# Workspace FFN: two batches in flight between residual sum and product, x reloaded once summed, output summed in a ring of four

### Which function is being tuned?

```python
ws = broadcast(workspace)                       # 16 slots x 512 per batch
for _ in range(2):
    logits = rms(x, norm_pre_w) @ compete_w.T + compete_b
    vals, idx = top_k(swapaxes(logits, 1, 2), 4)
    wgt = softmax(vals)
    wx = x @ write_w.T + write_b
    written = einsum('bsk,bskd->bsd', wgt, gather(wx, idx))
    ws = rms(ws + written, norm_post_w)
    q, kk, vv = x @ wq.T + bq, ws @ wk.T + bk, ws @ wv.T + bv
    att = softmax(q . kk * scale)               # per head, over the 16 slots
    x_b = (att @ vv) @ out_proj_w.T + out_proj_b
    x = rms(x + x_b, norm_post_w)               # rms(v, w) = v * rsqrt(mean(v*v) + eps) * w
```

### Which lines change?

The list of VectorE is put in another order, so that the residual sum of a batch stands ahead of the product of the batch before it, and `residual(b)` waits for product b-2 (its row of y is free) and no longer for b-1. SyncE reloads X once the residual sum has read it, and GpSimd writes its sum into the row of x_first, of which there are now four; the store leaves from there. The loads of X count on two semaphores, one for each half of the eight batches, and the moments of the next group are taken in two halves. The transposes of the attention weights (`turn_att`) and ScalarE's copies of them (`copy_att`) are put apart into their halves. Two constants of the setup share memory with other tiles to make room.

```diff
-        x_first, out_sb = sb("x_first", [128, 2, C]), sb("out_sb", [128, 2, C])
+        x_first, out_sb = sb("x_first", [128, 4, C]), sb("out_sb", [128, 2, C])
+        out_b_row, out_b_part = y[:, 0, :], junk2[0:96, :]
...
-                    load_first(0)
-                    load_first(1)
+                        held.wait_ge(out_stored[b % 4], u.eight() * 32 + (b // 4 * 16 + 16))
+                        sp.dma_start(x_first[:, b % 4, :], x[u.eight() * NB + b]).then_inc(x_first_loaded[b % 4], 16)
+                    def store(b):
+                        held.wait_ge(out_ready, u.eight() * NB + (b + 3))
+                        sp.dma_start(x_out[u.eight() * NB + b], x_first[:, b % 4, :]).then_inc(out_stored[b % 4], 16)
+                    for b in range(4):
+                        load_first(b)
                     for b in range(NB):
-                        held.wait_ge(out_ready, u.eight() * NB + (b + 1))
-                        sp.dma_start(x_out[u.eight() * NB + b], out_sb[:, b % 2, :]).then_inc(out_stored[b % 2], 16)
-                        if b + 2 < NB:
-                            load_first(b + 2)
                         if not isinstance(u.q, int):
-                            sp.dma_start(X[i][:, b, :], x[(u.eight() + 2) * NB + b]).then_inc(x_loaded[i], 16)
+                            held.wait_ge(y_done, u.n() * NB + (b + 1))
+                            sp.dma_start(X[i][:, b, :], x[(u.eight() + 2) * NB + b]).then_inc(x_loaded[i][b // 4], 16)
+                        if b >= 1:
+                            store(b - 1)
+                        if 3 <= b < NB - 1:
+                            load_first(b + 1)
+                    store(NB - 1)
...
-                pool.tensor_tensor(out_sb[:, b % 2, :], out_sb[:, b % 2, :], x_first[:, b % 2, :], ALU.add).then_inc(out_ready, 1)
-                held.wait_ge(out_ready, m + 1)
+                pool.tensor_tensor(x_first[:, b % 4, :], out_sb[:, b % 2, :], x_first[:, b % 4, :], ALU.add).then_inc(out_ready, 1)
+                held.wait_ge(out_ready, m + 3)
...
@@ residual and final (VectorE)
-                    dve.wait_ge(final_done, m) if not (isinstance(m, int) and m == 0) else None
+                    at_least(dve, final_done, m - 1)
                     dve.tensor_tensor(y[:, b % 2, :], xb_ps[b % 2][:, :], X[u.pair()][:, b, :], ALU.add).then_inc(y_done, 1)
...
-                        at_least(dve, out_stored[b % 2], u_stores(u) * 64 + (b // 2 * 16 + 16))
+                        dve.wait_ge(out_ready, u.eight() * NB + (b + 1))
...
@@ VectorE's list
                 if u.exists():
-                    final(0)
                     residual(1)
...
                 if u.exists():
+                    final(0)
+                    residual(2)
                     final(1)
-                    residual(2)
-                    final(2)
                     residual(3)
...
                 if u.exists():
+                    final(2)
+                    residual(4)
                     final(3)
-                    residual(4)
...
                 if u.exists():
+                    residual(6)
                     final(5)
-                    residual(6)
+                    residual(7)
                     final(6)
-                    residual(7)
...
                     final(7)
+                if after.exists() and not after.second():
+                    moments_of(after, 0)
...
                 if after.exists() and not after.second():
-                    moments_of(after)
+                    moments_of(after, 1)
...
@@ TensorE's list
                 if u.exists():
-                    for half in range(2):
-                        pe.wait_ge(att_done, u.n() * 2 + (half + 1))
-                        pe.wait_ge(sc_done, u.n() * 2 + (half + 1))
-                        for b in range(4):
-                            last = pe.transpose(SC[half][:, b * 128:(b + 1) * 128], att[:, half, b * 128:(b + 1) * 128], identf[:, :])
-                        last.then_inc(attT_filled, 1)
+                    value_out(1)
...
                 if u.exists():
-                    value_out(1)
+                    turn_att(0)
                     mix(0)
...
                 if u.exists():
+                    turn_att(1)
                     value_out(2)
...
@@ ScalarE's list
-                    for half in range(2):
-                        act.wait_ge(attT_filled, u.n() * 2 + (half + 1))
-                        at_least(act, xb_filled, (u.n() - 1) * NB + (half * 4 + 4))
-                        act.activation(attT[half][:, :, :], SC[half][:, :].rearrange("p (b t) -> p b t", b=4), ACT.Copy).then_inc(attT_done, 1)
                     values(1)
+                    copy_att(0)
                     squares(0)
+                    copy_att(1)
                     values(2)
...
                     squares(2)
+                    squares(3)
                     values(5)
-                    squares(3)
                     squares(4)
```

More of the change, by code:

```diff
@@ L1247, in workspace_ffn @@
         bq_wide = sb("bq_wide", [128, CK, 128])
-        write_b_row, out_b_row, post_row = sb("write_b_row", [128, C]), sb("out_b_row", [128, C]), sb("post_row", [128, C])
+        write_b_row, post_row = sb("write_b_row", [128, C]), sb("post_row", [128, C])
         ws_first = sb("ws_first", [128, C])
         out_b_parts, ones_rows = sb("out_b_parts", [96, C], BF16), sb("ones_rows", [96, 128], BF16)
-        out_b_part = sb("out_b_part", [96, C], BF16)
         neg_half = sb("neg_half", [128, NB])
@@ L1292, in workspace_ffn @@
         small_in, big_in, const_ready, preset = sem("small_in"), sem("big_in"), sem("const_ready"), sem("preset")
-        x_loaded = [sem(f"x_loaded{i}") for i in range(2)]
-        out_stored = [sem(f"out_stored{i}") for i in range(2)]
-        x_first_loaded = [sem(f"x_first_loaded{i}") for i in range(2)]
+        x_loaded = [[sem(f"x_loaded{i}_{h}") for h in range(2)] for i in range(2)]
+        out_stored = [sem(f"out_stored{i}") for i in range(4)]
+        x_first_loaded = [sem(f"x_first_loaded{i}") for i in range(4)]
         out_ready = sem("out_ready")
@@ L1345, in _ @@
             for dst, src in ((write_b_row, write_b), (out_b_row, out_b), (post_row, norm_post)):
-                sp.dma_start(dst[:, :], src.rearrange("(o n) -> o n", o=1).to_broadcast([128, C])).then_inc(small_in, 16)
+                sp.dma_start(dst if dst is out_b_row else dst[:, :], src.rearrange("(o n) -> o n", o=1).to_broadcast([128, C])).then_inc(small_in, 16)
             for i in range(2):
                 for b in range(NB):
-                    sp.dma_start(X[i][:, b, :], x[i * NB + b]).then_inc(x_loaded[i], 16)
+                    sp.dma_start(X[i][:, b, :], x[i * NB + b]).then_inc(x_loaded[i][b // 4], 16)
             for dst, src in ((write_sb, write_wT), (wk_sb, wkT), (wv_sb, wvT), (wq_sb, wq), (wo_sb, out_wT)):
@@ L1352, in _ @@
             held = Held(sp, sp_passed)
-            for i in range(2):
+            for i in range(4):
                 sp.sem_inc(out_stored[i], 16)
+            sp.sem_inc(out_ready, 2)
             def step(f, u, after):
@@ L1361, in load_first @@
                     def load_first(b):
-                        sp.dma_start(x_first[:, b % 2, :], x[u.eight() * NB + b]).then_inc(x_first_loaded[b % 2], 16)
-                    load_first(0)
-                    load_first(1)
+                        held.wait_ge(out_stored[b % 4], u.eight() * 32 + (b // 4 * 16 + 16))
[5 more added lines that the diff above has]
+                        load_first(b)
                     for b in range(NB):
-                        held.wait_ge(out_ready, u.eight() * NB + (b + 1))
-                        sp.dma_start(x_out[u.eight() * NB + b], out_sb[:, b % 2, :]).then_inc(out_stored[b % 2], 16)
-                        if b + 2 < NB:
-                            load_first(b + 2)
                         if not isinstance(u.q, int):
-                            sp.dma_start(X[i][:, b, :], x[(u.eight() + 2) * NB + b]).then_inc(x_loaded[i], 16)
+                            held.wait_ge(y_done, u.n() * NB + (b + 1))
[5 more added lines that the diff above has]
+                    store(NB - 1)
             units(sp, step)
-            for i in range(2):
-                sp.wait_ge(out_stored[i], 16 + 16 * B // 2)
+            for i in range(4):
+                sp.wait_ge(out_stored[i], 16 + 16 * B // 4)
         @block.gpsimd
@@ L1451, in add_first @@
                 held.wait_ge(final_done, u.n() * NB + (b + 1))
-                held.wait_ge(x_first_loaded[b % 2], (u.eight() * (NB // 2) + (b // 2 + 1)) * 16)
-                pool.tensor_tensor(out_sb[:, b % 2, :], out_sb[:, b % 2, :], x_first[:, b % 2, :], ALU.add).then_inc(out_ready, 1)
-                held.wait_ge(out_ready, m + 1)
+                held.wait_ge(x_first_loaded[b % 4], (u.eight() * 2 + (b // 4 + 1)) * 16)
```

(31 more changed lines are left out.)

### Where does the old version spend its time?

The page is one execution under the profiler, slowest core; times in us unless marked ns, Lnnn a source line. Parts: engine busy times, 40 slices in busy tenths (PEclk is TensorE's granted clock), DMA queues, the critical chain, the costliest instruction groups (busy, mean ns, idle before and its releaser), DMA issues. The chain is left out here.

```text
span 4036.0 us, 86194 instructions
## 1 busy us (share of the span) xinstructions
PE 3624.9 (90%) x24451; PEld 1808.3 (45%) x24451; DVE 2861.6 (71%) x4477; ACT 2582.2 (64%) x6419; POOL 1597.4 (40%) x2090
## 2 busy tenths in 40 slices
PE   5999999999999996699999799999976988889896
PEld 1222222222222221577778544444444654655563
DVE  5888888888888885577777577777764455444545
ACT  2777777777777775577777577777762534445353
POOL 6444444444444440666666122222221242332323
PEclk9999999999999998799999999999998999999998
DMA  7777777777777762333333133333323030120202
GB/s 113 125 120 125 120 125 120 125 120 124 120 125 121 123 107 72 103 113 113 112 113 115 58 93 93 93 94 94 94 74 110 1 126 2 64 65 33 95 1 79
DMA packets 342550, 385.82 MB, mean 96 GB/s; under 512 B 58432, under 2 KB 223040, under 8 KB 342336
## 3 DMA queue, kind: packets, MB, share of 16 engines
q1 hardware_dynamic: 315712, 348.69, 40.2%
q10 hardware_dynamic: 26624, 34.63, 3.3%
HBM read 196.52 MB, written 84.93 MB: 70 GB/s over the span
## 5 line engine op out<-in xcount | busy, mean ns | idle before, releaser
L302 DVE TENSOR_REDUCE a_neg_max<-a_max_ps 128x2 f32<-128x1024 f32 x1024 | 1201.3, 1219 | 195.3 <-PE a_max_ps L354 171.2
L380 ACT ACTIVATE a_P<-a_ring_ps 128x512 f32<-128x512 f32 x2048 | 1084.3, 602 | 382.4 <-PE a_ring_ps L336 379.4
L354 PE MATMUL a_max_ps<-a_K,a_Q 96*128 96x512 bf16 x2048 | 621.2, 385 | 44.0 <-DMA a_K<-a_k_split 39.8
L336 PE MATMUL a_ring_ps<-a_Q,a_K 98*128 98x512 bf16 x2048 | 617.6, 382 | 6.3 <-DMA a_Q<-a_max_rows 4.1
L365 PE MATMUL a_pv_ps<-a_P,a_V 128*32 128x512 f32 x4096 | 544.9, 604 | 1.8 <-ACT a_out_sb L385 1.8
L336 PEld LDWEIGHTS a_ring_ps<-a_Q,a_K 98*128 98x128 bf16 x2048 | 159.1, 96 | 660.2 <-ACT a_P L380 585.3
L1163 ACT ACTIVATE c_P<-c_s_ps,c_bias 128x128 f32<-128x128 f32 x1024 | 362.2, 368 | 137.8 <-DVE c_bias L1035 128.6
L1092 PE MATMUL c_s_ps<-c_KD,c_qT 128*128 128x512 f32 x512 | 276.0, 621 | 33.4 <-ACT c_qT L1154 28.9
L1031 DVE TENSOR_REDUCE c_neg_max<-c_s_ps 128x4 f32<-128x512 f32 x256 | 175.5, 686 | 162.2 <-PE c_s_ps L1093 162.2
L354 PEld LDWEIGHTS a_max_ps<-a_K,a_Q 96*128 96x128 bf16 x2048 | 183.1, 98 | 220.7 <-issue 42.5
L256 POOL TENSOR_SCALAR a_var_eps<-a_mean_var 128x1 f32<-128x1 f32 x64 | 12.2, 191 | 648.4 <-DVE a_mean_var L318 648.1
(11 more groups left out here) (250 smaller groups left out, 7245.3 us busy)
## 6 DMA issues: line engine op xcount, KB each, us to landing
a_Q<-a_q_split SPq DMA_DIRECT2D x384, 128.0 KB
a_K<-a_k_split SPq DMA_DIRECT2D x384, 128.0 KB
heads_out<-a_out_sb ACTq DMA_DIRECT2D x128, 256.0 KB, 2.3
a_x_in<-in_x_dram SPq DMA_DIRECT2D x64, 256.0 KB, 3.6
a_c_in<-in_ctx_dram SPq DMA_DIRECT2D x64, 256.0 KB
a_cT_in<-in_ctxT_dram SPq DMA_DIRECT2D x64, 256.0 KB
b_x_in<-in_x_dram SPq DMA_DIRECT2D x64, 256.0 KB, 2.8
b_o_in<-heads_out SPq DMA_DIRECT2D x64, 256.0 KB
```

Of the source, the lines that this page charges most:

```text
L302: dve.tensor_reduce(neg_max[:, p, 2 * u:2 * u + 2], max_ps[u % 2][:, :, :], AX.X, ALU.max, negate=True).then_inc(max_taken, 1)
L336: pe.matmul(ring(s, use_of(k))[:, :], K[i][:, h, n:n + 128], Q[i][:, h, :], start=True, stop=True).then_inc(scores_filled, 1)
L354: last = pe.matmul(max_ps[u % 2][:, j, :], Q[i][0:KROW, h, m:m + 128], K[i][0:KROW, h, :], start=True, stop=True)
L380: act.activation(P[p][k // NT][:, k % NT, :], ring(s, use_of(k))[:, :], ACT.Exp, scale=SCALE).then_inc(exp_done, 1)
```

### What were the times without the change?

| | before |
|---|---|
| time, median of 3 runs | 4041.53 us (4039.82 to 4044.03) |
| profiled execution, its own time | 4037.83 us |
| its span | 4036.0 us |
| mean granted clock of TensorE, share of full speed | 0.972 |
| busy over the span: PE, DVE, ACT, POOL | 90%, 71%, 64%, 40% |
| first and last residual sum (L1533), start | 3114.4 us, 4026.9 us |

### What happened to the run time?

The kernel now needs 2.3% less time.

The change made the kernel faster: median 3949.90 us (3946.06 to 3952.62) against 4040.68 us (4038.95 to 4044.03), ratio 0.9774 (95% interval 0.9757 to 0.9791). The forecast was 3946 us, 3900 to 3990.

A forecast was written before the change was run, and what follows sets the result against it. The last stage was taken as bound by the slot chain, held up by batches in VectorE's order. Gains of 22, 78 and 12 us sum to 112, taken as 95 likeliest: 3946 us, range 3900 to 3990.

The forecast's parts named there:

- First-pass steps, 2.8 us each: VectorE copies gT 2.8 us late, behind product 2; with two batches in flight, eight such steps give about 22 us.
- Second-pass steps, 13 us each: Six steps: about 10 of 12.4 us excess over the first pass, plus 2.8 for the gT copy; 78 us.
- the ring and the early reload: Second-pass steps: four rows end products' store waits, x reloaded once summed loads some 10 us earlier; about 10 us each.
- Two causes: Second-pass step's 12.4 us excess: a product waits 2.57 us for a store, the moments another 4.68 us for x.
- The last two steps, 12 us: The two last steps, without a reload of x, give perhaps 12 us together.
- The reduction from 112 to 95 us: Sum of 112 us cut to 95 as likeliest: GpSimd's additions slow overlapping products, TensorE's order keeps some waits.
- The strongest way to slower: Second pass: GpSimd's additions set the pace, each of 64 products costs another microsecond, nothing gained; about 4100 us, slower 0.03.

### Why was the prediction right, and where its account was not?

The time fell by 91 us, from 4040.7 to 3949.9 us; 95 us had been taken as likeliest. The direction and the size were right. The account of where the time would come from was half wrong. A step is counted here from one rescaling of the logits (`lr`) on VectorE to the next; a batch's product waits for y_r, the reciprocal root mean square that ScalarE and GpSimd make from its residual sum.

**Main cause.** The main cause is the order of VectorE's list, residual sum ahead of the product before it, so that the round trip of one batch through ScalarE and GpSimd runs beside the next batch. With that order alone (and ScalarE's square of batch 3 moved to match) the kernel before took 3983.8 us, 59 of the 91 us, and VectorE's waits for y_r fell from 154.3 to 37.4 us. It shortened the second-pass step with a reload from a mean of 64.9 to 59.8 us, the first-pass step from 54.8 to 53.2 us, and the stretch from the last slot chain to the end from 95.8 to 82.1 us. In the kernel after, taking the early reload away cost 20 us and taking the ring of four away cost 13 us, each give or take 6. Adding the three gives 92 us; the parts were not each removed from every other, so the sum is a check and not a proof. What the order itself gives by letting the slot chain's links start sooner, and what by letting the eight batches end sooner, no run separates.

**First-pass steps, 2.8 us each: mis-sized.** In the kernel before, VectorE copied the transposed gathered rows (gT) 2.8 us after TensorE had them, behind the product of batch 2. The prediction took the whole delay as gain in eight steps: 22 us. Measured were 1.8 us each, 14 us; 1.4 us in the six steps away from the turns of the program's loop and 1.9 and 3.9 us in the two at its turns, where the clock differed. The trace of before had said as much: of the 2.8 us TensorE itself stood idle for the copy only 1.49 us. The copy did come 2.3 us sooner counted from lr, but TensorE has the values of batch 5 and the mix of batch 4 ahead of the write projection in its own list, so that the projection started 1.5 us after gT was ready (3614.37 to 3615.86), and only about 1 us sooner than before. A link that is freed on one in-order engine can be held by the next one's list.

**Second-pass steps, 13 us each: nearly sized, wrongly explained.** Measured were 10.4 us in each of six, 62 us instead of 78. The prediction named VectorE's order as what holds the stage up, but gave it only 2.8 us a step, for the gT copy, and 10 us to the ring and the early reload. The order alone gave 5.1 us a step; undone in the kernel after, the early reload was worth 3.4 us and the ring 1.5 us. The step that failed reads: "Two causes show: a product waits 2.57 us for a store, and the moments wait another 4.68 us for x, which is reloaded only after the store is issued". Both waits did go, but they were not the main causes. Both hung on something earlier, namely that the eight batches ended late. In the same second-pass step the last reload of x is issued 41.5 us behind lr before, 35.7 us with the new order alone (the reload still behind the store), and 32.8 us after: 5.8 of the 8.7 us come from the order. With the reload alone moved, ahead of its own store, the last reload was still issued 4.7 us after its sum (3560.02 to 3564.76), behind the store of batch 6 in SyncE's list, and the kernel took 4029.6 us. Moving single copies did not give the gain either: with the copies of gT and of the keys (kd) moved ahead while one batch stayed in flight, the gT copy came 4.6 us sooner in a second-pass step, the workspace row 0.3 us, kd waited for TensorE, and the kernel took 4029.3 us.

**The clock.** The prediction had no term for TensorE's clock, and part of the second pass's excess was that. In a second-pass step before, TensorE sat idle 2.90 us for the gT copy, and the write projection after it took 5.09 us instead of 3.60 us. TensorE's row of that projection, kernel before, then kernel after:
```profile
3477.66 5.09 PE L1781 MATMUL d_F<-d_write_sb,d_gT 128*128 128x512 f32 x8 [2.90 <-DVE d_gT L1614]
```
```profile
3506.64 3.60 PE L1794 MATMUL d_F<-d_write_sb,d_gT 128*128 128x512 f32 x8
```
The same stretches by windows (start and end, us, busy us and instructions of PE, PEld, DVE, ACT and POOL, then the granted clock as a share of full speed, DMA share, GB/s), again before, then after:
```profile
3476.10:3481.00 4.90, 3.34 (x5) 1.58 (x6) 2.80 (x5) 1.29 (x4) 2.01 (x3) 0.65 0.47 162
```
```profile
3507.30:3512.30 5.00, 5.00 (x18) 1.50 (x16) 1.76 (x4) 1.93 (x5) 3.11 (x5) 1.00 0.42 149
```
The granted clock had a mean of 0.65 in those 4.9 us, so part of them at 1.2 and not 2.4 GHz; in the kernel after it stays at 1.00 through the step. The 1.5 us are part of what the order saves, since the copy no longer comes late: with the order alone none of these matmuls took over 0.67 us, against up to 1.19 us before. The wait does not cost the clock each time: of the six second-pass steps with a reload five show 5.1 to 5.4 us behind a wait of 2.9 us, and the first shows 3.67 us. A second loss stands behind the moments' wait for x, with a granted clock of 0.53 and 0.78 in two stretches of 5 us (3510.9 to 3520.9): the transposes of the normalised x took a mean of 320 ns before, 307 ns with the order alone and 280 ns after, so this one goes mainly with that wait. The Trainium skill, "TensorE: Matmul & The Clock Gate", section "HAM oscillation — how this bites in real kernels", describes a kernel whose bursts of matmuls, with waits for DMA between them, start at the slow clock again after each wait; the trace of before shows the like behind a wait for a copy (idle 2.90 us, then 5.09 against 3.60 us), in five of six steps and not in each.

**The last two steps, 12 us: right,** 12.5 us measured. The new order alone gave them (95.8 to 82.1 us in its profiled execution).

**The reduction from 112 to 95 us: right in size, in part by luck.** It was not worked out from rows, and what fell short were the two terms above, by 8 and 16 us. The reasons given hold in part. TensorE's order did keep waits: VectorE's waits for the mix rose from 38.3 to 91.3 us. GpSimd's additions did not slow the products as feared: the median product into out_sb went from 820 to 752 ns, and the additions went from 1272 to 1567 ns. In the last stretch, though, where a product and an addition often start together, 11 of 16 products took 1.85 to 1.86 us.

**The strongest way to slower,** GpSimd as the pace of the second pass, did not come, but a trace of it is there: in second-pass steps the workspace row waits for GpSimd, which has an addition ahead of it (1.78 us in one such step, 10.7 us over six), and these steps remain about 2 us longer than a plain first-pass step (54.5 against 52.2 us).

### What carries over to other kernels?

Where several in-order engines pass items around through a few buffer rows, look first whether one more item can be in flight in the rows that are there (start the next item ahead of finishing the last; y had two rows all along), since the waits for stores and loads that the profile shows further down may in the main be this lateness handed on: here the order alone gave 59 of 91 us. More buffer rows and earlier loads come second: here they were worth 13 and 20 us on top of the order. When a link is moved ahead on one engine, read the next engine's list at that place before counting the gain, and look for slow-clock matmuls behind the wait that goes.

### What did the runs show of the hardware that was not expected?

Of an addition on GpSimd and a product on VectorE that overlap, the one that starts clearly later is slowed. An addition and a product, kernel before, and then a product and an addition, kernel after:
```profile
3474.25 1.26 POOL L1453 TENSOR_TENSOR d_out_sb<-d_out_sb,d_x_first 128x512 f32<-128x512 f32 x1 [0.37 <-POOL d_y_r L1392]
```
```profile
3512.22 0.75 DVE L1556 SCALAR_TENSOR_TENSOR d_out_sb<-d_y,d_y_r,d_post_row 128x512 f32<-128x512 f32 x1 [1.25 <-POOL d_y_r L1401]
3512.46 1.63 POOL L1462 TENSOR_TENSOR d_x_first<-d_out_sb,d_x_first 128x512 f32<-128x512 f32 x1 [0.37 <-POOL d_y_r L1401]
```
Before, the addition began first and took 1.26 us, and the product, begun 0.2 us later, 1.58 us; after, the product began first and took 0.75 us, and the addition 1.63 us. The Trainium skill, "SBUF — State Buffer", section "SBUF: two separate sides", says that VectorE (with two inputs from SBUF, as the product has) and GpSimd share a port pair that whichever starts first holds for the whole instruction. Both traces agree in which one is slowed; the extra 0.83 and 0.37 us are somewhat less than the overlaps of 1.04 and 0.51 us. Where both start within 0.05 us it is the product that pays, though its record begins first: 15 products of the kernel before and 11 of the kernel after took 1.83 to 1.86 us, beside additions of 1.26 to 1.27 us; there the recorded starts do not bear the rule out.

At the two turns of the program's loop (every fourth step) the step is longer: in the kernel before 58.4 and 58.5 us against 53.9 us for the same kind of step away from the turns. TensorE's first matmul behind one turn, all engines' timeline of the kernel before:
```profile
3388.91 7.31 PE L1700 MATMUL d_SC<-d_A,d_XT 128*128 128x128 f32 x51 [2.90 <-issue]
```
TensorE waits 2.90 us there for nothing that the profile shows, and the granted clock of the two slices of some 8.4 us around it is 0.87 and 0.92. In the kernel after, one of the two such steps shows 1.00 throughout and takes 54.6 us, the other falls to 0.82 and takes 56.4 us.
